# A tangent in place of the sigmoid of a logarithm, behind each tile's first two GELU blocks

### What does this kernel compute?

```python
xn = layernorm(x)
Z  = layernorm(xn) * gamma + beta
A  = sigmoid(Z @ Wa.T + ba);  P = cumprod(A, axis=1)
S  = cumsum((Z @ Wb.T + bb) / (P + 1e-8), axis=1)
h  = P * (h0 + S)
attn = (Z @ Wc.T + bc) * h + xn
ffn  = gelu(xn @ ternary(W1).T + b1) @ ternary(W2).T + b2      # 1024 hidden
out  = x + attn + ffn
```

### Which lines change?

`keep = sigmoid(v)` becomes `tanh(v / 2)`, and since `2 * sigmoid(v) = 1 + tanh(v / 2)`, VectorE forms `b * tanh + b` in two passes (`b` being the biased in projection). So `h` is held doubled: the state starts at twice `h0`, and the last scaling is halved. The tangents of a tile stand behind its GELU blocks 0 and 1. Around tile 0 more is changed: the sums of beta times the projection weights move from TensorE to VectorE (`beta` is broadcast by a DMA); Wb and Wc are loaded ahead of W1; the first gates are done in halves; W2's magnitudes are summed after the first gates; the high parts of the first GELU blocks are put off; the first up block waits for half of W1 only and takes x's high part first.

```diff
-            sp.wait_ge(piece_loaded[PIECES - 2], 16)
-            sp.dma_start(w1_rows.rearrange("p (f d) -> p f d", d=D),
-                         W1.rearrange("(f p) d -> p f d", p=P)).then_inc(w1_loaded, 16)
             for i, w in ((1, Wb), (2, Wc)):
                 sp.dma_start(w_proj[:, i * KB:(i + 1) * KB, :],
                              w.rearrange("(k p) d -> p k d", p=P)).then_inc(proj_loaded[i], 16)
+            sp.dma_start(w1_rows.rearrange("p (f d) -> p f d", d=D),
+                         W1.rearrange("(f p) d -> p f d", p=P)).then_inc(w1_loaded, 16)
...
                     pool.wait_ge(down_summed, PAIRS * t)
+                if t == 0 and f < 2:
+
+                    pool.wait_ge(w1_turned[f], 16)
...
+            act.dma_start(beta_rows[:], beta.rearrange("(a d) -> a d", a=1).broadcast_to([P, D])
+                          ).then_inc(beta_loaded, 16)
...
             magnitude_sums(0, w1_rows, magnitudes, w1_loaded)
             high_first(1, z_turned, slot[3], z_hi[0], z_hi_first)
-            for k in range(KB):
-                half = slice(k * FF, (k + 1) * FF)
-                magnitude_sums(1 + k, w2_rows[:, half], magnitudes[:, half], w2_loaded[k])
-            high_weights(slot[2], KB, NPROJ, 2)
+            high_weights(turned_rest, KB, NPROJ, 2)
+
+            def first_gates():
+                act.wait_ge(bias_ready, 1)
+                for h in range(2):
+                    for e in range(KB):
+                        act.wait_ge(first_gate_summed, KB * h + e + 1)
+                        mm = nc.scalar.activation(gate[0][:, e, h * HALF:(h + 1) * HALF], first_gate(h, e), ACT.Sigmoid,
+                                                  bias=bias_gate[:, e:e + 1], scale=1.0 / PROJ_SCALE)
+                        mm.then_inc(gate_done if h == 1 else first_gate_done, 1)
 
...
-            def keeps(t):
-
-                for e in range(KB):
-                    act.wait_ge(log_done, KB * t + e + 1)
-                    nc.scalar.activation(keep[:, e, :], keep[:, e, :], ACT.Sigmoid).then_inc(keep_done, 1)
+            def balance(t, e):
+
+                act.wait_ge(log_done, KB * t + e + 1)
+                nc.scalar.activation(keep[:, e, :], keep[:, e, :], ACT.Tanh, scale=0.5).then_inc(keep_done, 1)
...
+                                     scale=0.5 / (PROJ_SCALE * PROJ_SCALE)).then_inc(mixed_done, 1)
+
+            first_gates()
             high_first(0, x_turned, x_turn_slot[0], x_hi, x_hi_first)
-            log(0, 0)
+            for k in range(KB):
+                half = slice(k * FF, (k + 1) * FF)
+                magnitude_sums(1 + k, w2_rows[:, half], magnitudes[:, half], w2_loaded[k])
             high_first(1, x_turned, x_turn_slot[1], x_hi, x_hi_first)
-            log(0, 1)
-            keeps(0)
+            for e in range(KB):
+                log(0, e)
             for t in range(TILES):
                 for f in range(FB):
                     act.wait_ge(up_summed, FB * t + f + 1)
@@ -497,9 +517,16 @@
                         act.wait_ge(g_lo_done, n)
                     nc.scalar.activation(gelu[:, f % G_BUFFERS, :], slot[f % 2][:], ACT.Gelu,
                                          bias=par[:, B1 + f:B1 + f + 1], scale=1.0 / ROW_SCALE).then_inc(gelu_done, 1)
-                    if f >= 1:
+                    if f < KB:
+                        balance(t, f)
+                    if t == 0 and KB <= f < G_BUFFERS:
+
+                        g_high(t, f - KB)
+                        if f == G_BUFFERS - 1:
+                            g_high(t, f - 1)
+                    elif f >= (G_BUFFERS if t == 0 else 1):
                         g_high(t, f - 1)
-                    if t + 1 < TILES and f == (3 if t == 0 else 1):
+                    if t + 1 < TILES and f == (4 if t == 0 else 1):
                         high_z(t + 1)
                     if 1 <= t < TILES - 1 and f == 3:
                         high_x(t + 1)
...
                     gates(t + 1)
                     for e in range(KB):
                         log(t + 1, e)
-                    keeps(t + 1)
...
-            def sum_beta(dst, j0, j1):
-
-                pe.wait_ge(beta_weighted, KB if j0 == 0 else 2 * KB)
-                for j in range(j0, j1):
-                    for k in range(KB):
-                        mm = nc.tensor.matmul(dst[:, j - j0:j - j0 + 1], w_beta[:, k, j * P:(j + 1) * P], ones[:],
-                                              start=(k == 0), stop=(k == KB - 1))
-                mm.then_inc(beta_summed, 1)
...
-                for e in range(KB):
-                    c = slice(h * HALF, (h + 1) * HALF)
-                    for n, (w, z) in enumerate(((w_hi, z_hi[0]), (w_lo, z_hi[0]), (w_hi, z_lo[0]))):
-                        if n == 2:
-                            pe.wait_ge(z_lo_first, h + 1)
+                for e, low_z in ((0, False), (1, False), (0, True), (1, True)):
+                    if low_z:
+                        pe.wait_ge(z_lo_first, h + 1)
+                    elif h == 1 and e == 1:
+
+                        pe.wait_ge(mean_floored, 1)
+                    for n, (w, z) in enumerate(((w_hi, z_lo[0]),) if low_z else ((w_hi, z_hi[0]), (w_lo, z_hi[0]))):
                         for k in range(KB):
-                            mm = nc.tensor.matmul(slot[e][:, c], w[:, k, e * P:(e + 1) * P], z[:, half_subs(h), k, :],
-                                                  start=(n == 0 and k == 0), stop=(n == 2 and k == KB - 1))
-                    if h == 1:
-                        mm.then_inc(gate_summed, 1)
+                            mm = nc.tensor.matmul(first_gate(h, e), w[:, k, e * P:(e + 1) * P], z[:, half_subs(h), k, :],
+                                                  start=(not low_z and n == 0 and k == 0), stop=(low_z and k == KB - 1),
+                                                  skip_group_check=True)
+                    if low_z:
+                        mm.then_inc(first_gate_summed, 1)
...
-            keep_warm(12)
-            for h in range(2):
-                pe.wait_ge(zn_done, HSUBS * (h + 1))
-                turn_half(h, zn, slot[2 + h], z_turned)
-                if h == 0:
-                    sum_beta(slot[1][:, HALF + KB:HALF + 2 * KB], 0, KB)
+            keep_warm(8)
+            pe.wait_ge(zn_done, HSUBS)
+            turn_half(0, zn, slot[2], z_turned)
+            pe.wait_ge(gamma_ready, 1)
+            turn_weights(turned_rest, 1, 3)
+            pe.wait_ge(zn_done, SUBS)
+            turn_half(1, zn, slot[3], z_turned)
...
             project_gates_half(0)
-
-            pe.wait_ge(bias_ready, 1)
-            average_magnitude(0, 1, slot[1][:, HALF:HALF + 1])
-            turn_weights(slot[2], 1, 3)
+            average_magnitude(0, 1, slot[2][:, HALF:HALF + 1])
             pe.wait_ge(z_hi_first, 2)
-            pe.wait_ge(mean_floored, 1)
             project_gates_half(1)
             pe.wait_ge(xn_done, HSUBS)
-            pe.wait_ge(z_lo_first, 2)
             turn_half(0, xn, x_turn_slot[0], x_turned)
-            pe.wait_ge(gate_done, 1)
+            pe.wait_ge(xn_done, SUBS)
+            pe.wait_ge(first_gate_done, KB)
+            pe.wait_ge(proj_lo, 2 * KB)
+            turn_half(1, xn, x_turn_slot[1], x_turned)
+            pe.wait_ge(gate_done, KB)
+            project(0, in_slot, KB).then_inc(in_summed, 1)
             average_magnitude(1, 1 + KB, slot[0][:, HALF:HALF + 1])
-            pe.wait_ge(proj_lo, 2 * KB)
-            pe.wait_ge(beta_weighted, 2 * KB)
-            project(0, in_slot, KB).then_inc(in_summed, 1)
-            pe.wait_ge(gate_done, 2)
-            pe.wait_ge(xn_done, SUBS)
-            turn_half(1, xn, x_turn_slot[1], x_turned)
-            pe.wait_ge(mean_floored, 2)
-            sum_beta(slot[0][:, HALF + KB:HALF + NPROJ], KB, NPROJ)
             pe.wait_ge(x_lo_first, 1)
             project(0, read_slot, 2 * KB).then_inc(read_summed, 1)
...
-                        pe.wait_ge(w1_turned, 32)
-                        pe.wait_ge(x_lo_first, 2)
+                        pe.wait_ge(w1_turned[0], 16)
+                        pe.wait_ge(x_hi_first, 2)
                         if f == 0:
 
                             pe.wait_ge(decay_done, KB)
-                            pe.wait_ge(bias_ready, 2)
+                            pe.wait_ge(mean_floored, 2)
+                        else:
...
+                passes = [(k, n) for k in range(KB) for n in range(2)]
+                if t == 0 and f == 0:
+
+                    passes = [(k, n) for n in range(2) for k in range(KB)]
+                for k, n in passes:
+                    if t == 0 and f == 0 and (k, n) == (0, 1):
+                        pe.wait_ge(x_lo_first, 2)
...
+            def sum_beta(j0, j1):
+
+                for j in range(j0, j1):
+                    if j % KB == 0:
+                        dve.wait_ge(proj_loaded[j // KB], 16)
```

(155 more changed lines are left out.)

7 lines of the change are left out of this document (removed).

### Where does the old version spend its time?

The page is one execution under the profiler, slowest core; times in us unless marked ns, Lnnn a source line. Parts: engine busy times, 40 slices in busy tenths (PEclk is TensorE's granted clock), DMA queues, the critical chain, the costliest instruction groups (busy, mean ns, idle before and its releaser), DMA issues.

```text
span 203.9 us, 3151 instructions
## 1 busy us (share of the span) xinstructions
PE 196.8 (97%) x1232; PEld 123.4 (61%) x1232; DVE 134.4 (66%) x184; ACT 139.8 (69%) x133; POOL 137.3 (67%) x131
## 2 busy tenths in 40 slices
PE   5699999999999999999999999999999999999994
PEld 4485664445858844444689744444689744446994
DVE  3886999999999587779996446867172225281023
ACT  2149999996967979956947579948978057729100
POOL 1647998999999899793989815674980035655600
PEclk9999999999999999999999999999999999999999
DMA  6996279550555414051631315053801300000014
GB/s 178 275 334 196 51 188 211 171 101 2 113 99 103 154 51 93 13 103 26 117 66 51 103 56 103 0 103 59 150 0 51 130 28 0 0 0 3 0 60 146
DMA packets 39961, 18.81 MB, mean 92 GB/s; under 512 B 29686, under 2 KB 39692, under 8 KB 39948
## 3 DMA queue, kind: packets, MB, share of 16 engines
q1 hardware_dynamic: 39904, 18.62, 36.7%
q10 hardware_dynamic: 44, 0.01, 0.0%
HBM read 7.09 MB, written 4.19 MB: 55 GB/s over the span
## 4 chain that ended last, share of the span: by engine, by line
PE 73%; POOL 8%; ACT 6%; DVE 6%; DMA 2%; issue 2%; SPq 1%; ACTq 0%; POOLq 0%
PE slot L663 25%; PE slot L563 23%; PE slot L649 19%; POOL g_lo L373 4%; PE slot L656 3%; ACT g_hi L478 2%; DMA gelu<-in_L_attn_Wa_dram 2%; DVE keep L838 2%; POOL zn L330 2%; ACT g_lo L426 2%; PE slot L584 2%; POOL rsqrts L317 1%; DVE bn L734 1%; ACT gelu L498 1%; SPq L235 1%
## 5 line engine op out<-in xcount | busy, mean ns | idle before, releaser
L373 POOL TENSOR_TENSOR g_lo<-gelu,g_hi 128x1024 f16<-128x1024 f32 x32 | 73.3, 2314 | 40.9 <-ACT g_hi L478 40.8
L498 ACT ACTIVATE gelu<-slot,par 128x1024 f32<-128x1024 f32 x32 | 35.6, 1113 | 29.6 <-PE slot L649 29.5
L649 PE MATMUL slot<-x_hi,w1T 128*128 128x512 f16 x128 | 38.1, 379 | 0.0
L649 PE MATMUL slot<-x_lo,w1T 128*128 128x512 f16 x128 | 38.1, 379 | 0.0
L663 PE MATMUL slot<-w2T,g_lo 128*128 128x256 f16 x256 | 33.2, 273 | 0.0
L478 ACT CAST g_hi<-gelu 128x1024 f16<-128x1024 f32 x32 | 32.8, 1040 | 0.0
L663 PE MATMUL slot<-w2T,g_hi 128*128 128x256 f16 x256 | 28.9, 273 | 0.5 <-ACT g_hi L478 0.5
L877 DVE TENSOR_TENSOR rows<-slot,rows 128x512 f32<-128x512 f32 x15 | 10.3, 690 | 28.5 <-PE slot L656 27.0
L663 PEld LDWEIGHTS slot<-w2T,g_hi 128*128 128x128 f16 x256 | 24.9, 98 | 4.7 <-ACT g_hi L478 1.1
L663 PEld LDWEIGHTS slot<-w2T,g_lo 128*128 128x128 f16 x256 | 25.0, 98 | 2.8
L563 PE MATMUL slot<-z_hi,w_hi 128*128 128x512 f16 x88 | 22.6, 379 | 0.1
(11 more groups left out here) (91 smaller groups left out, 255.9 us busy)
## 6 DMA issues: line engine op xcount, KB each, us to landing
out_dram<-rows SPq DMA_DIRECT2D x15, 256.0 KB, 2.1
rows<-in_L_attn_X_dram SPq DMA_DIRECT2D x3, 1024.0 KB, 6.4
rows<-in_L_attn_X_dram SPq DMA_DIRECT2D x4, 256.0 KB, 3.5
g_hi<-in_L_ffn_W_dram SPq DMA_DIRECT2D x1, 1024.0 KB, 6.5
gate<-in_L_ffn_W_dram SPq DMA_DIRECT2D x2, 512.0 KB, 7.9
gelu<-in_L_attn_Wa_dram SPq DMA_DIRECT2D x1, 256.0 KB, 4.8
gelu<-in_L_attn_Wb_dram SPq DMA_DIRECT2D x1, 256.0 KB, 6.8
gelu<-in_L_attn_Wc_dram SPq DMA_DIRECT2D x1, 256.0 KB, 6.9
```

Source lines behind the costliest of these rows:

```text
L373: nc.gpsimd.tensor_tensor(g_lo[:, f, :], gelu[:, f % G_BUFFERS, :], g_hi[:, f, :], ALU.subtract).then_inc(g_lo_done, 1)
L498: nc.scalar.activation(gelu[:, f % G_BUFFERS, :], slot[f % 2][:], ACT.Gelu, bias=par[:, B1 + f:B1 + f + 1], scale=1.0 / ROW_SCALE).then_in ...
L649: mm = nc.tensor.matmul(dst[:, c], w1T[:, f, k, :], xs[:, half_subs(half), k, :], start=(k == 0 and n == 0), stop=(k == KB - 1 and n == 1))
```

### What were the times without the change?

| | before |
|---|---|
| median of 3 runs | 205.59 us (204.18 to 206.0) |
| profiled execution, its own time | 205.98 us |
| profiled execution, span | 203.9 us |
| granted TensorE clock, mean | 1.0 |
| PE busy | 196.8 us (97%) |
| ACT busy | 139.8 us (69%) |
| POOL busy | 137.3 us (67%) |
| DVE busy | 134.4 us (66%) |

### Did it help?

| | before | after |
|---|---|---|
| median | 205.07 us (204.18 to 206.0) | 213.88 us (212.85 to 215.5) |
| profiled execution, its own time | 205.98 us | 214.62 us |
| profiled execution, span | 203.9 us | 212.8 us |

What follows compares the result with a forecast made beforehand. TensorE, almost without a gap from 52.8 us, was taken as the bound. Of 2.9 us gained in tile 0, VectorE's doubled passes leave 0.3; with another 0.3 for VectorE opening sooner, 205.6 becomes 205.0 us, range 202.8 to 207.0.

Steps and rivals of the forecast that it cites:

- the opening: Tile 0: without the beta sums and with halved gates, the first up projection near 27.5 instead of 30.31, about 2.9 us earlier.
- later tiles hide the rest: Tiles 1 to 3: VectorE waits for TensorE 1.3 us or more ahead of its terms, so the added 1.29 us mostly fits.
- 2.6 us per tile: VectorE's terms: a tangent needs two passes where the sigmoid needed one, 1.29 us more per term.
- the output sums that free the first slot of tile 1: End of tile 0: VectorE's first two output sums end at 70.35, where TensorE wants the slot at 67.75; 0.3 us stay.
- somewhat earlier: Before tile 1: the transposed z_lo, behind VectorE's same queue, sets the same limit somewhat earlier; no size given.
- VectorE's start: Tile 0: VectorE's statistics hardly move, 28.6 against 28.77, as the second decay scan now waits for the W2 mean.
- The 0.3 us that the forecast took off: Opening: another 0.3 us off the total because VectorE may well open sooner than put.
- The slower case that was named: Each tile: tangent not sharing GELU's table, up to three more 1.28 us loads between first GELUs; some 209 us.

### Why was the prediction wrong?

The forecast was 205.0 us, from 205.6, by this sum: the opening makes tile 0's first up block 2.9 us earlier, VectorE's doubled pass takes 2.6 us of it back in tile 0, later tiles hide the rest. Measured were 213.88 us against 205.07.

The main cause is VectorE's doubled pass in tile 0, together with what it pushes: with a single pass per term and everything else of the change kept the kernel took 207.67 us (1.1% above before), and with the tangent and its double pass alone, put into the kernel before, 216.83 us (5.1% above; there VectorE also waited 1.68 us for the tangent).

- **"2.6 us per tile" was the step that failed.** The two passes do last 1.28 and 1.29 us, and the two terms of tile 0 cost 2.66 us by the rows. But the prediction kept the norms between them at 9.29 us. They stood at the edge of GpSimd's low GELU parts: in the kernel before they began 2.7 us ahead of these, in the changed kernel 1.4 us ahead (42.89 against 44.25). Norms that run in the parts' time take 2.16 us each; with GpSimd held back for them eight took 3.15 us together, and with a single pass per term they were back at 9.25 us. So the passes cost VectorE 2.66 us and 2.93 us more of waiting norms (some 0.8 us of it hidden, as the gates waited for the transposed `z_lo` almost as long as for the scan). The two numbers that show it stood in the trace of before: eight norms in 9.29 us there, eight in 2.66 us two tiles later, with GpSimd idle. I took the 9.29 us for a fixed duration.

```profile
116.61 2.66 DVE L757 TENSOR_SCALAR xn<-rows,minus_mean,rsqrts 128x256 f32<-128x256 f32 x8
```

- **The wrong end of the queue was named.** The prediction looked at the output sums that free the first slot of tile 1 (70.35 us). What bound was earlier in the same queue: tile 1's gates take the slot that the second scan of tile 0 reads, and that scan ended at 64.16 us. There it met TensorE, which waited 6.08 us. The prediction named a transposed `z_lo`, behind the same queue, as a limit "somewhat earlier" and put no number to it; it landed near 63.7 us, half a microsecond ahead of that scan.
- **The opening was mis-sized.** Forecast: first up block at 27.5 us, statistics at 28.6. Measured: 31.06 and 33.08. The new order did gain: from TensorE's first matmul on Wa (the gates' weights) to the first up block it took 20.8 us instead of 22.7. But with Wb, Wc and W1 loaded beside Wa, that first matmul came at 10.22 us instead of 7.59. With the wait in front of the weight loads put back it came at 7.93, the first up block at 28.20 and the statistics at 30.26; in how many executions by how much is open, as the medians (213.88 and 213.13 us) differ by 0.75 us only. The 2.1 us that were then gained on the first up block (28.20 against 30.31) come near the 2.9 of the forecast, but tile 1's gates still waited 6.08 us, as VectorE and GpSimd moved alike.
- **VectorE's start was held still.** It moved by 4.31 us (28.77 to 33.08), and TensorE's first up block by 0.75 only. Before, the statistics began 1.5 us ahead of that block, now 2.0 us behind it. By these rows that used up the 2.2 us by which the scan had been ahead of TensorE's gates, so that nearly all that the passes cost became a wait; with a single pass a wait of 1.28 us was left. The 0.3 us that the forecast took off because VectorE might open sooner had no row behind it.
- **The clock was not in the sum.** TensorE's granted clock fell to its lower level (0.50) during the wait and was back at 1.00 from 68 us; the gates, from 64.30 us, took 6.74 us in the chain instead of 5.18: 1.6 us.
- **What held.** From tile 1's start to the end it is 133.2 us with the second pass and without it, and 133.25 before the change: later tiles hide the pass, and ScalarE's savings there are worth nothing. The slower case that was named, a tangent with a table of its own, did not come: there is no table load between GELU and tangent in the timeline, only four loads in front of the GELUs, as before.

ScalarE of the changed kernel, tile 0:

```profile
31.97 1.28 ACT L518 ACT_TABLE_LOAD   x1
33.26 1.11 ACT L518 ACTIVATE gelu<-slot,par 128x1024 f32<-128x1024 f32 x1
34.27 1.05 ACT L476 ACTIVATE keep<-keep 128x1024 f32<-128x1024 f32 x1
35.22 1.10 ACT L518 ACTIVATE gelu<-slot,par 128x1024 f32<-128x1024 f32 x1
```

The rows add up: 1.5 us later end of the high down sums, 6.1 us of wait, 1.6 us of clock are 9.2 us, and tile 1 started 8.96 us late (the parts are read off timeline and chain, whose ends differ by some 0.2 us). Not tried: the tangent with the second pass placed elsewhere than between the norms, or the norms moved ahead of the first term.

### What carries over to other kernels?

A duration measured beside another engine's work is not a constant of that instruction: before moving a queue, look at what runs opposite each long group, and whether its unit time differs in other tiles of the same trace. On an engine that works without a gap from one buffer hand-over to the next, follow each added pass to the first consumer that waits for it, not to the last. ScalarE time saved where TensorE set the pace paid nothing here, and buying it with passes of an engine that had no gap cost more than the passes last (5.6 us of VectorE's time for 2.66).

### What did the runs show of the hardware?

- A norm (one VectorE instruction on 128x256 with one tensor in SBUF) took 0.40 us with GpSimd idle, and about 2.16 us beside GpSimd's operations on two tensors (10.49 us for five): one norm per operation. In one profile a norm lasted 10.13 us, through five such operations, until GpSimd's first pause of 0.30 us. It goes the other way too: one of these operations lasted 4.17 us instead of 2.13 beside a VectorE pass on two SBUF tensors (4.22 us). VectorE's passes that read PSUM and one SBUF tensor kept their 1.27 to 1.29 us in the same stretches.
- One norm per operation agrees with the Trainium skill, "SBUF — State Buffer", section "SBUF: two separate sides", by which VectorE and GpSimd hold a port pair in common as "an exclusive lock, not a bandwidth split", for a whole instruction. The 10.13 us show more than one instruction's wait.
- TensorE's granted clock, read by single microseconds, was 1.00 up to 60 us of the changed kernel, 0.50 (the lower of its two levels) from 61 to 67 us and 1.00 from 68 us; TensorE had no work from 58.2 to 64.3 us. With GpSimd held back for the norms it was 0.50 from 54 to 56 us, after 2.28 us without work. The kernel with a wait of 1.28 us kept 1.00.
